# Expert rows of the second layer scatter-added into two DRAM sums, with the retention spread between the expert tiles

### What does this kernel compute?

```python
# retention, 16 heads of 16, in chunks, state S per head
o_c = ((Q_c K_c^T) * decay_mask) V_c + (Q_c * gam_q) S
S   = gam_blk * S + (K_c * gam_k)^T V_c
ret = (silu(xn @ wg + bg) * group_norm(o)) @ wo + bo   # mean and variance of a head over all tokens
# experts: 64 of inner width 88, top 8 for each token, at most 128 tokens each
topk_w = 2.5 * scores[topk] / (sum(scores[topk]) + 1e-20)
y      = (silu(xn @ w_gate[e]) * (xn @ w_up[e])) @ w_down[e]     # rows of expert e
x      = x + ret + sum_k topk_w[k] * y[token, k] + shared_mlp(xn)
```

### Which lines change?

The rows of the normed input in DRAM get 64 more columns that hold the token's dense weights for all experts, so that a gathered row brings its weight for the tile's expert along. ScalarE applies this weight when it empties the down projection's bank. GpSimd then scatter-adds the 128 scaled rows into one of two sums in DRAM, by turns; a scatter-add waits until the one before it on the same sum has landed. Both sums are zeroed earlier in the program; an empty place of a tile points at rows behind the tokens. The gathers of y, its stores, and the weighted adds are gone; at the end both sums are loaded and added to x. The retention's steps are set between the expert tiles, a chunk for every seven tiles, and the eight PSUM banks are shared out: the expert tile has one bank for each of its four steps (0 to 3), the retention has 4 to 7. `CHUNK_TILES = 7` makes tile 63 the first of "chunk" 9. The core of the diff, with empty lines left out:

```diff
+        ROW1 = D + MOE[1].E
+        xn_d = [nc.dram_tensor("xn_d0", (T, D), F32, kind="Internal"), nc.dram_tensor("xn_d1", (T + P, ROW1), F32, kind="Internal")]
+        y_d = nc.dram_tensor("y_d0", (MOE[0].tiles * P, D), F32, kind="Internal")
+        sum_d = [nc.dram_tensor(f"sum_d{a}", (T + P, D), F32, kind="Internal") for a in range(2)]
...
+        rows_of = [v[:, :, :].rearrange("p n d -> p (n d)") for v in (xg, y_sb)]
+        def row1(j):
+            r = j % UNROLL
+            return rows_of[r // 4][:, r % 4 * ROW1:(r % 4 + 1) * ROW1]
+        def scaled(j):
+            b = j % 4
+            return rows_of[b // 2][:, 4 * ROW1 + b % 2 * D:4 * ROW1 + (b % 2 + 1) * D]
...
+        CHUNK_TILES = 7
+        assert NT * CHUNK_TILES + 6 <= MOE[1].tiles
+        def chunk_at(j):
+            return divmod(j, CHUNK_TILES)
+        def pair(c):
+            return c // PAIR, c % PAIR
...
+            zeros = xgT[:, :, :].rearrange("p b n -> p (b n)")
+            sp.wait_ge(zeroed, 1)
+            sp.dma_start(xn_d[1][T:T + P, :], zeros[:, 0:ROW1]).then_inc(ground_zero, 16)
+            for a in range(2):
+                sp.dma_start(sum_d[a][:, :].rearrange("(n p) d -> p n d", p=P),
+                             zeros[:, 0:D].unsqueeze(1).to_broadcast([P, NT + 1, D])).then_inc(ground_zero, 16)
...
+            sp.wait_ge(w_ready, 1)
+            sp.dma_start(xn_d[1][0:T, D:ROW1].rearrange("(n p) e -> p n e", p=P),
+                         scratch1["w_dense"].rearrange("p (n e) -> p n e", n=NT)).then_inc(w_stored, 16)
...
-            out_rows = out.rearrange("a (n p) d -> (a n) p d", p=P)
-            for n in range(NT):
-                sp.wait_ge(rwo_added, n + 1)
-                sp.dma_start(out_rows[n], x[:, n, :]).then_inc(out_stored, 16)
-            sp.wait_ge(out_stored, 16 * NT)
+            sp.wait_ge(ro_done, NT)
+            for a in range(2):
+                sp.wait_ge(added[a], 16 * MOE[1].tiles // 2)
+                for m in range(NT // 2):
+                    rows = slice(2 * m * P, 2 * (m + 1) * P)
+                    sp.dma_start(sums[a][:, 2 * m:2 * m + 2, :], sum_d[a][rows, :].rearrange("(n p) d -> p n d", p=P)).then_inc(sum_here[a][m], 16)
+            out_rows = out.rearrange("a (n p) d -> p (a n) d", p=P)
+            for m in range(NT // 2):
+                sp.wait_ge(out_ready, m + 1)
+                sp.dma_start(out_rows[:, 2 * m:2 * m + 2, :], x[:, 2 * m:2 * m + 2, :]).then_inc(out_stored, 16)
+            sp.wait_ge(out_stored, 16 * NT // 2)
             for l in range(2):
...
-            K = MOE[1].K
-            for n in range(NT):
-                if n >= 2:
-                    pool.wait_ge(own1_used, n - 1)
-                for k in range(K):
-                    if n == NT - 1 and k == K - 4:
-                        pool.wait_ge(gn_stat, 1)
-                        pool.tensor_tensor(gn_rstd, gn_ve, cst("minus_half")[:, 0:2], ALU.pow).then_inc(gn_pow, 1)
-                    at = n * K + k
-                    pool.indirect_dma_start(y_own1[n % 2][:, k, :], None, y_d[1][:, :],
-                                            bass.IndirectOffsetOnAxis(ap=place[:, at:at + 1], axis=0)).then_inc(own1_here[n % 2], 16)
+            def gather1(j):
+                if j >= UNROLL:
+                    pool.wait_ge(y_ready[1], j - UNROLL + 1)
+                pool.indirect_dma_start(row1(j), None, xn_d[1][:, :],
+                                        bass.IndirectOffsetOnAxis(ap=tokens[:, j:j + 1], axis=0)).then_inc(x_gathered[j % UNROLL], 16)
+            def scatter1(j):
+                a = j % 2
+                pool.wait_ge(y_ready[1], j + 1)
+                if j >= 2:
+                    pool.wait_ge(added[a], 16 * (j // 2))
+                pool.indirect_dma_start(sum_d[a][:, :], bass.IndirectOffsetOnAxis(ap=tokens[:, j:j + 1], axis=0),
+                                        scaled(j), None, compute_op=ALU.add).then_inc(added[a], 16)
+            AHEAD = 5
+            pool.wait_ge(tokens_ready[1], 1)
+            pool.wait_ge(xn_stored[1], 16)
+            pool.wait_ge(w_stored, 16)
+            pool.wait_ge(ground_zero, 16 * 3)
+            for j in range(AHEAD):
+                gather1(j)
+            pool.memset(rv_own, 0.0).then_inc(rv_zeroed, 1)
+            for j in range(MOE[1].tiles):
+                if j >= 1:
+                    scatter1(j - 1)
+                if j + AHEAD < MOE[1].tiles:
+                    gather1(j + AHEAD)
+                if j == NT * CHUNK_TILES + 5:
+                    pool.wait_ge(gn_stat, 1)
+                    pool.tensor_tensor(gn_rstd, gn_ve, cst("minus_half")[:, 0:2], ALU.pow).then_inc(gn_pow, 1)
+            scatter1(MOE[1].tiles - 1)
...
+                    w_dense = s["w_dense"].rearrange("p (n e) -> p n e", n=NT)
+                    step(tt(s["w_dense"], s["chosen"], s["score"], ALU.mult))
+                    step(tr(s["w_sum"], w_dense, AX, ALU.add))
+                    step(dve.tensor_scalar(s["w_sum"], s["w_sum"], 1e-20, None, ALU.add))
+                    step(dve.reciprocal(s["w_inv"], s["w_sum"]))
+                    dve.scalar_tensor_tensor(w_dense, w_dense, SCALE, s["w_inv"].unsqueeze(2).to_broadcast([P, NT, E]), ALU.mult, ALU.mult).then_inc(w_ready, 1)
...
+                    step(dve.tensor_scalar(s["empty"], bank[7][:, 0:64], 0.0, cst("token")[:, 0:1], ALU.is_equal, ALU.mult))
+                    dve.scalar_tensor_tensor(tokens[:, 0:64], bank[7][:, 0:64], float(T), s["empty"], ALU.add, ALU.add).then_inc(tokens_ready[l], 1)
...
+            def copy_rows1(j):
+                a.wait_ge(xgT_psum[1], j + 1)
+                if j >= 2:
+                    a.wait_ge(up_done[1], j - 1)
+                a.activation(xgT[:, j % 2, :], bank[0][:, 0:D], ACT.Copy).then_inc(xgT_ready[1], 1)
+            def silu1(j):
+                a.wait_ge(up_done[1], j + 1)
+                if j >= 2:
+                    a.wait_ge(act_done[1], j - 1)
+                a.activation(silu_g[:, j % 2, 0:MOE[1].I], bank[1][:, 0:MOE[1].I], ACT.Silu).then_inc(silu_done[1], 1)
+            def scale_y(j):
+                a.wait_ge(down_done[1], j + 1)
+                if j >= 4:
+                    a.wait_ge(added[j % 2], 16 * ((j - 4) // 2 + 1))
+                a.activation(scaled(j), bank[3][:, 0:D], ACT.Copy, scale=row1(j)[:, D + j:D + j + 1]).then_inc(y_ready[1], 1)
+            a.wait_ge(ground_zero, 16 * 3)
+            a.wait_ge(tokens_ready[1], 1)
+            a.wait_ge(sh_down_done[1], NT)
+            copy_rows1(0)
+            copy_rows1(1)
+            silu1(0)
+            a.wait_ge(rv_zeroed, 1)
+            for c in range(2):
+                for part in range(2):
+                    prep(*pair(c), part)
+            tiles = MOE[1].tiles
+            for j in range(tiles):
+                c, i = chunk_at(j)
+                if j + 2 < tiles:
+                    copy_rows1(j + 2)
+                if j >= 1:
+                    scale_y(j - 1)
+                if j + 1 < tiles:
+                    silu1(j + 1)
+                if i == 1 and 1 <= c <= NT:
+                    result(*pair(c - 1))
+                if i == 2 and c < NT:
+                    by_token(*pair(c))
+                if i == 6 and c + 2 < NT:
                     for part in range(2):
-                        prep(q + 1, r, part)
-                result(q, r)
-            a.wait_ge(rv_zeroed, 1)
-            by_token(0, 0)
-            a.wait_ge(rprep_done, 2 * PAIR)
-            steps(a, NT, retention, PAIR)
+                        prep(*pair(c + 2), part)
+            scale_y(tiles - 1)
...
-            def add_own1(q, r, k):
-                n, K = q * PAIR + r, MOE[1].K
-                rows = x[:, bass.ds(n, 1), :].rearrange("p a d -> p (a d)")
-                if k == 0:
-                    dve.wait_ge(own1_here[r], 16 * K * (q + 1))
-                else:
-                    dve.wait_ge(comb_step, (K - 1) * n + k)
-                ins = dve.scalar_tensor_tensor(rows, y_own1[r][:, k, :], weight[:, bass.ds(n * K + k, 1)], rows, ALU.mult, ALU.add)
-                ins.then_inc(comb_step if k < K - 1 else own1_used, 1)
...
+            def gated1(j):
+                I = MOE[1].I
+                dve.wait_ge(silu_done[1], j + 1)
+                if j >= 2:
+                    dve.wait_ge(actT_psum[1], j - 1)
+                dve.tensor_tensor(act[:, j % 2, 0:I], silu_g[:, j % 2, 0:I], bank[1][:, I:2 * I], ALU.mult).then_inc(act_done[1], 1)
+            def turned1(j):
+                dve.wait_ge(actT_psum[1], j + 1)
+                if j >= 2:
+                    dve.wait_ge(down_done[1], j - 1)
+                dve.tensor_copy(actT[:, j % 2, 0:P], bank[2][0:IC, 0:P]).then_inc(actT_ready[1], 1)
...
+            decay_keys(0, 0)
+            gated1(0)
+            decay_queries(0, 0)
+            dve.wait_ge(ld_mask, 16)
+            tiles = MOE[1].tiles
+            for j in range(tiles):
+                c, i = chunk_at(j)
```

(223 more changed lines are left out.)

119 lines of the change are left out of this document (49 added, 70 removed).

### What does the profiler show before the change?

The page is one execution under the profiler, slowest core; times in us unless marked ns, Lnnn a source line. Parts: engine busy times, 40 slices in busy tenths (PEclk is TensorE's granted clock), DMA queues, the critical chain, the costliest instruction groups (busy, mean ns, idle before and its releaser), DMA issues.

```text
span 749.7 us, 14475 instructions
## 1 busy us (share of the span) xinstructions
PE 669.7 (89%) x3612; PEld 487.1 (65%) x3612; DVE 561.5 (75%) x1329; ACT 274.0 (37%) x597; POOL 390.3 (52%) x484
## 2 busy tenths in 40 slices
PE   4997999999799898998998998979988999898845
PEld 4445777777577576676766776664568788665534
DVE  4994698889587787788786877759867566767766
ACT  2311455555354543343343442122334444322102
POOL 1226554444320583674754757400187887277772
PEclk9996899999999999999999999979999999966657
DMA  8578999999995920102202000110049999633333
GB/s 275 232 77 176 273 303 343 366 335 320 272 303 159 289 95 12 64 20 78 70 7 91 14 21 22 29 56 1 0 133 290 361 378 365 220 102 105 104 100 97
DMA packets 75608, 122.94 MB, mean 164 GB/s; under 512 B 11537, under 2 KB 51058, under 8 KB 75314
## 3 DMA queue, kind: packets, MB, share of 16 engines
q1 hardware_dynamic: 46962, 76.86, 33.0%
q0 software_dynamic: 10752, 29.37, 13.7%
q10 hardware_dynamic: 17856, 16.26, 6.7%
HBM read 100.44 MB, written 22.01 MB: 163 GB/s over the span
## 4 chain that ended last, share of the span: by engine, by line
PE 57%; POOL 13%; DVE 13%; issue 11%; DMA 4%; ACT 2%; POOLq 0%; DVEq 0%; SPq 0%; ACTq 0%
PE bank L1602 14%; PE bank L1626 9%; PE bank L1671 5%; PE bank L1722 5%; POOL xg L706 4%; POOL y_sb L706 4%; PE bank L1592 3%; PE bank L1767 3%; PE bank L1612 2%; PE bank L1686 2%; PE bank L1545 2%; PE bank L1701 2%; DMA ring_dn<-in_w_dn 2%; PE bank L1711 2%; PE bank L1704 2%
## 5 line engine op out<-in xcount | busy, mean ns | idle before, releaser
L597 POOL DMA_INDIRECT xg<-xn_d,token_idx x128 | 126.0, 984 | 42.7 <-POOL token_idx L590 24.9
L1602 PE MATMUL bank<-ring_up,xgT 128*128 128x176 f32 (+1 forms) x384 | 96.4, 373 | 5.5 <-issue 2.8
L640 POOL TENSOR_TENSOR xg<-xg,const 128x512 f32<-128x512 f32 x40 | 44.2, 1104 | 98.9 <-ACT xg L820 98.9
L590 POOL COPY token_idx<-tokens 128x1 int32 (+1 forms) x128 | 31.3, 245 | 101.0 <-DVE tokens L1127 52.7
L1602 PEld LDWEIGHTS bank<-ring_up,xgT 128*128 128x128 f32 x384 | 64.1, 193 | 22.9 <-issue 9.6
L742 ACT ACTIVATE xgT<-bank 128x256 f32<-128x256 f32 x128 | 49.0, 383 | 68.4 <-PE bank L1592 63.3
L1167 DVE TENSOR_TENSOR act<-silu_g,bank 128x176 f32<-128x176 f32 (+1 forms) x128 | 37.3, 291 | 46.5 <-ACT silu_g L757 35.5
L757 ACT ACTIVATE silu_g<-bank 128x176 f32<-128x176 f32 (+1 forms) x128 | 35.9, 280 | 71.7 <-PE bank L1602 68.5
L1174 DVE COPY y_sb<-bank 128x256 f32<-128x256 f32 x128 | 53.2, 416 | 3.7 <-PE bank L1626 1.5
L819 ACT ACTIVATE xg<-bank 64x512 f32<-64x512 f32 x40 | 23.7, 593 | 78.0 <-PE bank L1671 78.0
L1245 DVE TENSOR_TENSOR xg<-bank,const 128x512 f32<-128x512 f32 x40 | 27.6, 690 | 32.1 <-ACT xg L820 32.0
(11 more groups left out here) (242 smaller groups left out, 1663.8 us busy)
## 6 DMA issues: line engine op xcount, KB each, us to landing
y_d<-y_sb ACTq DMA_DIRECT2D x124, 128.0 KB
arena<-in_w_up SPq DMA_DIRECT2D x34, 352.0 KB, 6.8
ring_up<-in_w_up SPq DMA_DIRECT2D x65, 176.0 KB, 6.4
ring_up<-in_w_up SPq DMA_DIRECT2D x32, 352.0 KB
arena<-in_w_dn SPq DMA_DIRECT2D x34, 192.0 KB, 7.4
ring_dn<-in_w_dn SPq DMA_DIRECT2D x65, 96.0 KB, 5.2
arena<-in_w_qkv SPq DMA_DIRECT2D x8, 768.0 KB, 5.1
ring_dn<-in_w_dn SPq DMA_DIRECT2D x32, 192.0 KB
```

What stands on the lines that cost most here:

```text
L597: pool.indirect_dma_start(xg[:, r, :], None, xn_d[l][:, :], bass.IndirectOffsetOnAxis(ap=token_idx[:, r:r + 1], axis=0)).then_inc(x_gather ...
L640: pool.tensor_tensor(swap[:, b, :], swap[:, b, :], cst("sin")[:, half * HALF:(half + 1) * HALF], ALU.mult).then_inc(sin_done, 1)
L1602: ins = pe.matmul(bank[2 + b][:, 0:2 * I], xgT[:, b, k * P:(k + 1) * P], expert_weights(l, r)[0][:, k * 2 * I:(k + 1) * 2 * I], start=(k = ...
```

### How long did it take before?

| | before |
|---|---|
| timed runs, median (lowest to highest) | 758.76 us (754.64 to 761.86) |
| profiled execution: time, span of the core | 751.52 us, 749.7 us |
| busy in the span: PE, VectorE, ScalarE, GpSimd | 669.7, 561.5, 274.0, 390.3 us |
| bytes moved by DMA | 122.94 MB |
| mean granted TensorE clock | 0.929 |

### What did the forecast say?

It took GpSimd's two issues per tile (2.5 us) and TensorE's near-equal chain as bounds: start 565 us, 64 tiles at 2.6 us (166 us), 12 us at the end, 743 us of span; likeliest time 748 us, range 726 to 790 us.

### Faster or slower?

Change in run time: +4.8%.

The changed kernel takes 795.99 us (median of four runs, 792.04 to 798.62), the kernel before 759.55 us beside it. The ratio is 1.0484, 95% interval 1.0413 to 1.0556: slower by 4.8%, and above the range of the prediction. The span of the profiled execution is 790.2 us against 749.7. One run further down, of the kernel whose scaled rows are stored from ScalarE's queue, lay 1.5% above the fastest of its kernel and is left out of its time and ratio, but its trace is the one kept of that kernel.

What follows compares the result with a forecast made beforehand.

Steps and rivals of the forecast that it cites:

- the price of the scatter-add: GpSimd in the second layer's expert loop: each indirect transfer issued at 1.25 us, so 2.5 us a tile, 160 us for 64.
- a start: Start of the second layer's expert loop, expected near 565 us of the span.
- The mechanism: Expert loop: GpSimd issues two indirect transfers per tile, 2.5 us, with TensorE's cycle near it at 2.4 us.
- The strongest way to the other side: Expert loop: scatter-add lands in about 7 us per tile pair, or TensorE's clock drops; near 790 us; slower over 1%: 0.30.
- the forecast's own sum: Whole span: start near 565 us, 64 times 2.6 us is 166 us, about 12 us at the end: 743 us.
- 9 us over it: Whole kernel: the timed median stood 9 us over the profiled span, so about 750 us; likeliest put at 748 us.
- TensorE's chain through its single banks: Expert tile: 1.46 us of matmuls, two elementwise steps of 0.24 us and three handovers, estimated at 2.4 us.
- the retention's matmuls mostly in its gaps: TensorE in the expert loop: about 39 us at full clock, 0.6 a tile, mostly fitting while silu and gating run.
- The clock: TensorE in the expert loop: its clock may drop with its gaps, stretching the chain to 3.2 us a tile, near 790 us.
- The tail: After the loop: last scatter-add, loading two sums, adding and storing, about 12 us.

### Why was the prediction wrong?

**The main cause.** The second layer's expert loop is paced by GpSimd's issuing of two indirect transfers per tile, and the accumulating one is dear: 1.59 us to issue against 0.99 for a gather, each with 0.30 us before the next. That is 3.18 us a tile; the tiles were measured at 3.24 us. With the add alone taken out of the scatter, its issue took 0.99 us, the tile 2.76 us, and the kernel 761.9 us, 1.3% over the kernel before instead of 4.8% (its output then holds the last row written to a place and not the sum). With the scatter taken off GpSimd altogether (a plain store from ScalarE's queue in its place, the expert rows left out of the output) the tile took 2.40 us and the kernel 735.65 us, 2.6% less than before (interval 1.9 to 3.2%).

**The step that failed** is the price of the scatter-add. The prediction priced both transfers of a tile at the 1.25 us at which the gathers of y were issued, so 2.5 us for GpSimd and 2.6 us for the tile. The scatter-add cost 1.89 us with its gap. The tile thus took 0.64 us more than forecast, and 64 times 0.64 is 41 us of the 47 us by which the span missed (743 forecast, 790.2 measured). The rest is a tail 8 us longer and a start 2 us earlier than forecast. The mechanism, two issues a tile on GpSimd as the nearest bound, was right; the size of one term was not. The strongest way to the other side that was named, a landing of about 7 us that holds the next scatter-add back, came near the measured time with the wrong mechanism: the landing took 4.3 us, two tiles left it 6.5, and with four sums in place of two (half of the expert rows left out of the output, the tail the same), where no such wait was left, the ratio stayed at 1.0490 against 1.0484. Nor does its figure follow: 7 us for a pair of tiles is 3.5 us a tile, not the 3.2 us that gave 790, and by the forecast's own sum the time would be some 810 us. The forecast itself has a slip of this kind: 743 us of span and 9 us over it are 752 us, not 750 or 748.

**The other terms.**
- TensorE's chain through its single banks was estimated at 2.4 us a tile, with the retention's matmuls mostly in its gaps. It shows only where GpSimd doesn't pace the loop: 2.40 us on average with the scatter taken off it. That the figure agrees is partly luck: a tile without retention took 2.18 us there, less than estimated, and one with 36 of its matmuls 2.95 us, so they did not fit into the gap. In the changed kernel all this was hidden behind GpSimd.
- The clock: granted 0.86 on average over the changed kernel's loop, where TensorE idled for GpSimd's rows (158.0 us busy of 202), and 1.00 from 575 to 720 us with the scatter gone, the upper of its two levels, 2.4 GHz. With GpSimd relieved, the same steps on TensorE kept the upper level, so the lower clock here followed GpSimd's pace. It cost the loop little: GpSimd's 3.18 us a tile leave 0.06 of the 3.24 us for everything else, some 4 us over 64 tiles. The Trainium skill says in "TensorE: Matmul & The Clock Gate", section "Part 1: The HAM clock gate", that "the default state is throttled, and activity releases the throttle"; by that rule a TensorE that idles for rows loses clock, and the two stretches agree.
- The tail, the last scatter-add included, was put at 12 us and took 20 us (770.3 to 790.2 us). Left out was the output projection, 9.72 us for 32 matmuls. Before, eight adds of gathered rows ran beside it; now the loads of the two sums do, and the adds of the projection and the sums to x follow it.
- Even at about the price that the scatter had been given, the change doesn't win: with the plain scatter the kernel is 1.3% slower than the one before (interval 0.6 to 2.1%), its tile at 2.76 us against the 2.6 forecast, though GpSimd's own cycle was 2.56 us and TensorE's chain took 2.40 us. From 670 to 680 us the granted clock was 0.56 there and the scatters came up to 4.6 us apart. What makes up the rest of the excess wasn't separated.

**What it traded.** The combine before also lived on GpSimd, 64 gathers at 1.25 us, 80 us behind the experts. The change took those away and put in 64 scatter-adds at 1.89 us, 121 us. The expert stage before, at 1.51 us a tile with one gather, was full on TensorE (58.94 of 60 us busy), so the retention had to lengthen it there, to 2.40 us a tile as the kernel without the scatter shows; the second, dearer issue made it 3.24 us on GpSimd. Making room on VectorE (57 us less) brought nothing in the loop, where it was busy 68 of 202 us. That GpSimd's time is what counts shows in the other direction too: a fill of 128x512 floats put on GpSimd for every tile, 0.4 us more of its cycle, brought the kernel from 1.0484 to 1.0715 of the time before; such work would have been free on an engine with slack.

The Trainium skill says in "DMA: Bandwidth & Descriptors", section "SWDGE vs HWDGE vs iDMA", that accumulating during a DMA can be had from GpSimd alone, whose cores compute the descriptors in software. The trace agrees with the second half as far as it goes: the issue's time on GpSimd rises with the packets of the transfer, 0.99 us at 48 and 1.59 us at 144. That no other engine can issue it, no run here shows.

### What carries over to other kernels?

Price a new kind of transfer at the engine that issues it, from a row of that kind, and where there is none, give it a range of its own: here the bytes and the landing looked harmless and the issue did the damage. When a change moves work between stages, add up each engine's busy time per tile in the new loop; here the one that issues the indirect transfers was the fullest, although its share of the whole span (52% here) says nothing of it. And look at what the removed work had been covering, as the output projection at the end.

### What did the runs show that I had not expected?

- An accumulating scatter of 128 rows of 1 KB is recorded as 144 packets, a plain one or a gather as 48, and takes 1.59 instead of 0.99 us on GpSimd.
- The DMA engines were busy for 0.78 of the changed kernel's loop at 166 GB/s, and 0.65 at 195 GB/s with the plain scatter over its own loop. The add costs the DMA engines time as well as GpSimd.
- A fill's record began 1.02 us into the 1.59 us of the scatter-add before it and lasted 1.11 us, where a fill of the same size elsewhere in the changed kernel took 0.53 us. Why is open. The trace of that kernel has no landing for its scatter-adds.
- At the lower clock TensorE can be slower than GpSimd, and the two limits change places within one loop: between 670 and 682 us with the plain scatter GpSimd waited 1.3 to 2.3 us for each scaled tile.
